# Turned-block division and moved normalisation in the first of two cross-attentions

## What was changed

In the first attention alone, the values' unused 16 columns of every head hold ones, so one matmul a head gives numerators in 16 rows and the denominator in the next 16; the even heads fill one half of the bank and the odd heads the other. VectorE then turns the bank in 32x32 blocks, takes the maximum with a tiny number, inverts 16 denominators a token row, multiplies, and turns the result back. The second attention keeps the old scheme, for which GpSimd clears the values once more. The normalised tokens of batches 4 to 7 in the first attention, and all those of `normalise_second`, are computed by ScalarE (scale and bias, the bias from GpSimd) and no longer by VectorE. The split of the first pattern blocks comes after the last step, and the transfers of mask, rotary tables, gate, `pvt` and `oiw` are issued after the first attention.

```diff
+        turned = rden = tk[:, 0:512]
+        turned4 = turned.rearrange("p (a t i) -> p a t i", a=2, i=2 * HD)
+        scaled = tk[:, 512:768]
+        den, rec = (tk[:, at:at + 16].rearrange("p (a t) -> p a t", a=2) for at in (768, 784))
...
-                        sp.dma_start(mask_w, mask_d.rearrange("p t k -> p (t k)")).then_inc(mask_in, 16)
-                        sp.dma_start(maskT_w, maskT_d).then_inc(mask_in, 16)
-                    if n == 3:
-                        sp.dma_start(ropeA, ropeA_d).then_inc(mask_in, 16)
-                        sp.dma_start(ropeB, ropeB_d).then_inc(mask_in, 16)
-                        sp.dma_start(gate, gate_d).then_inc(gate_in, 16)
-                        sp.dma_start(pvt, pv_d).then_inc(pvt_in, 16)
-                    if n == 4:
-                        sp.dma_start(oiw, oiw_d).then_inc(pvt_in, 16)
...
+            sp.dma_start(mask_w, mask_d.rearrange("p t k -> p (t k)")).then_inc(mask_in, 16)
+            sp.dma_start(maskT_w, maskT_d).then_inc(mask_in, 16)
+            sp.dma_start(ropeA, ropeA_d).then_inc(mask_in, 16)
+            sp.dma_start(ropeB, ropeB_d).then_inc(mask_in, 16)
...
+                if j == 5:
+                    sp.dma_start(gate, gate_d).then_inc(gate_in, 16)
+                    sp.dma_start(pvt, pv_d).then_inc(pvt_in, 16)
+                    sp.dma_start(oiw, oiw_d).then_inc(pvt_in, 16)
...
-                pool.wait_ge(fveps_done, k + 1)
-                pool.tensor_tensor(frstd[:, tiles(b)], fveps, mhalf, ALU.pow).then_inc(frstd_done, 1)
+                pool.tensor_tensor(fnmean, fmv[:, tiles(b), 0], minus, ALU.mult).then_inc(fveps_done, 1)
+                pool.wait_ge(fveps_done, 3 * k + 2)
+                pool.tensor_tensor(frstd[:, tiles(b)], fveps, mhalf, ALU.pow).then_inc(fveps_done, 1)
+                pool.wait_ge(fveps_done, 3 * k + 3)
+                pool.tensor_tensor(fnbias[:, tiles(b)], fnmean, frstd[:, tiles(b)], ALU.mult).then_inc(frstd_done, 1)
...
-            pool.memset(Vpad.rearrange("p b h m -> p (b h m)"), 0.0).then_inc(cleared, 1)
+            pool.memset(Vpad.rearrange("p b h m -> p (b h m)"), 1.0).then_inc(cleared, 1)
...
+            pool.wait_ge(pv_ps, 2 * B)
+            pool.memset(Vpad.rearrange("p b h m -> p (b h m)"), 0.0).then_inc(cleared, 1)
...
+            def normalise(n):
+                act.wait_ge(rstd_done, n + 1)
+                act.wait_ge(xn_done, 2 * n)
+                act.wait_ge(xt_ps, n - 1)
+                for t in range(2):
+                    act.activation(xn[:, n % 2, t, :], x_sb[:, n * 2 + t, :], ACT.Identity, bias=nbias[:, n % 2, t:t + 1],
+                                   scale=rstd[:, n % 2, t:t + 1]).then_inc(xn_done, 1)
+
+            def normalise_second(k):
+                b = k % B
+                out = xn2[:, k % 2] if k < B else xn_all[:, 2 * b:2 * b + 2, :]
+                act.wait_ge(frstd_done, k + 1)
+                if 2 <= k < B:
+                    act.wait_ge(xt2_ps, k - 1)
+                for t in range(2):
+                    at = 2 * b + t
+                    act.activation(out[:, t, :], x_sb[:, at, :], ACT.Identity, bias=fnbias[:, at:at + 1],
+                                   scale=frstd[:, at:at + 1]).then_inc(xn2_done, 1)
+
             def invert(n, c):
 
-                r = rden[:, S * c:S * c + S]
-                act.wait_ge(pv_ps, 2 * n + c + 1)
-                if n > 0:
-                    act.wait_ge(attn_done, 2 * n + c - 1)
-                act.activation(r, ps[:, PV_BANK + c, S:2 * S], ACT.Ln, bias=tiny[:, 0:1]).then_inc(ln_done, 1)
-                act.wait_ge(ln_done, 2 * n + c + 1)
-                act.activation(r, r, ACT.Exp, scale=-1.0).then_inc(rden_done, 1)
+                r, i = rden[:, S * c:S * c + S], 2 * n + c
+                act.wait_ge(pv_ps, i + 1)
+                act.wait_ge(attn_done, i - 1)
+                act.activation(r, ps[:, PV_BANK + c, S:2 * S], ACT.Ln, bias=tiny[:, 0:1]).then_inc(half_read, 1)
+                act.wait_ge(half_read, i + 1)
+                act.activation(r, r, ACT.Exp, scale=-1.0).then_inc(div_step, 1)
 
             def attend(layer):
                 lo, hi = B * layer, B * layer + B
                 for n in range(lo, hi):
-                    if n > lo:
+                    if layer == 1 and n > lo:
                         invert(n - 1, 1)
                     exponentials(n, (0, 1))
...
+                    if n + 4 < hi and layer == 0:
+                        normalise(n + 4)
+                    if n - 2 >= lo:
+                        normalise_second(n - 2)
                     if layer == 1:
                         invert(n, 0)
                     exponentials(n, (6, 7))
-                    if layer == 0:
-                        invert(n, 0)
                     if n + 3 < hi and layer == 0:
                         copy_xt(n + 3)
...
+                    act.activation(Vpad[0:SK, 2 * j:2 * j + 2].rearrange("p b h m -> p (b h) m")[:, :, 0:HD],
+                                   ps[0:SK, bank, :].rearrange("p (h m) -> p h m", m=HD), ACT.Copy).then_inc(v_raw, 1)
+                    return
...
+                    pe.wait_ge(half_read if layer == 0 else attn_done, 2 * n + c - 1)
                 elif c == 0:
                     pe.wait_ge(mT_done, n + 2)
                 if c == 1 and layer == 1 and b + 3 < B:
                     pe.wait_ge(q_pre, b + 4)
                 pe.wait_ge(v_done, 4 * layer + b // 2 + 1)
-                for den in range(2):
-                    for a in range(2):
+                for half in range(2):
+                    for a in range(2) if layer == 1 else (half,):
                         for j in range(4):
                             h = 8 * c + 2 * j + a
-                            lhsT = par[0:SK, a, :] if den else Vpad[0:SK, b, h, :]
-                            ins = mm(ps[32 * j:32 * j + 32, PV_BANK + c, S * den:S * den + S], lhsT,
-                                     PT[layer][0:SK, h, :], a == 0, a == 1)
+                            lhsT = par[0:SK, a, :] if layer == 1 and half == 1 else Vpad[0:SK, b, h, :]
+                            ins = mm(ps[32 * j:32 * j + 32, PV_BANK + c, S * half:S * half + S], lhsT,
+                                     PT[layer][0:SK, h, :], layer == 0 or a == 0, layer == 0 or a == 1)
                 ins.then_inc(pv_ps, 1)
...
             def divide(n, c):
-                dve.wait_ge(rden_done, 2 * n + c + 1)
+                i = 2 * n + c
+                if n >= B:
+                    dve.wait_ge(div_step, 3 * 2 * B + i - 2 * B + 1)
+                    dve.wait_ge(proj_ps, n)
+                    dve.tensor_tensor(attnT[:, c, :], ps[:, PV_BANK + c, 0:S], rden[:, S * c:S * c + S], ALU.mult
+                                      ).then_inc(attn_done, 1)
+                    return
+                dve.wait_ge(pv_ps, i + 1)
+                dve.transpose(turned, ps[:, PV_BANK + c, :]).then_inc(half_read, 1)
+                dve.wait_ge(half_read, i + 1)
+                dve.tensor_scalar(den, turned4[:, :, :, HD], TINY, None, ALU.max).then_inc(div_step, 1)
+                dve.wait_ge(div_step, 3 * i + 1)
+                dve.reciprocal(rec, den).then_inc(div_step, 1)
+                dve.wait_ge(div_step, 3 * i + 2)
+                dve.tensor_tensor(scaled.rearrange("p (t a d) -> p a t d", a=2, d=HD), turned4[:, :, :, 0:HD],
+                                  rec.unsqueeze(3).to_broadcast([P, 2, S // 32, HD]), ALU.mult).then_inc(div_step, 1)
+                dve.wait_ge(div_step, 3 * i + 3)
                 if n > 0:
                     dve.wait_ge(proj_ps, n)
-                dve.tensor_tensor(attnT[:, c, :], ps[:, PV_BANK + c, 0:S], rden[:, S * c:S * c + S], ALU.mult
-                                  ).then_inc(attn_done, 1)
+                dve.transpose(attnT[:, c, :], scaled).then_inc(attn_done, 1)
...
                         low_queries(n + 2)
                     if n + 2 < B:
                         maxima(n + 2, 0)
-                    if n + 4 < B:
-                        normalise(n + 4)
                     if n > 0:
                         add_projection(n - 1)
                     if n + 2 < B:
                         maxima(n + 2, 1)
                     if n > 0:
                         stats_second(n - 1)
-                    if n == B - 1:
-                        dve.wait_ge(kbr_done, B)
-                        dve.wait_ge(xt_ps, B)
-                        for s in range(2):
-                            split_patterns(0, s, None)
                     divide(n, 0)
-                    if n > 0:
-                        normalise_second(n - 1)
                     if n >= 2:
                         low_part(n - 2, R_BANK + 1)
...
             divide(7, 1)
             low_part(6, 0)
+            dve.wait_ge(kbr_done, B)
+            dve.wait_ge(xt_ps, B)
+            split_patterns(0, 0, None)
             add_projection(7)
             stats_second(7)
```

(69 more changed lines are left out.)

## The computation

```python
def _layernorm(x, axis=-1, eps=1e-05):
    m = jnp.mean(x, axis=axis, keepdims=True)
    v = jnp.var(x, axis=axis, keepdims=True)
    return (x - m) / jnp.sqrt(v + eps)

# first cross-attention: 8 batches x 256 tokens x 256, 77 context rows, 16 heads of 16
def _L0_xattn_ref(x0, x1, x2, Wq, bq, Wk, bk, Wv, bv, Wp, bp):
    q = _split_heads(x0 @ Wq.T + bq)
    k = _split_heads(x1 @ Wk.T + bk)
    v = _split_heads(x2 @ Wv.T + bv)
    dp = -SCALE * jnp.einsum('bhqd,bhkd->bhqk', q, k)
    attn = jax.nn.softmax(dp, axis=-1)
    out = jnp.einsum('bhqk,bhkd->bhqd', attn, v)
    out = out.transpose(0, 2, 1, 3).reshape(x0.shape[0], x0.shape[1], DIM)
    return out @ Wp.T + bp

x = x + jnp.tanh(g_xattn[0]) * _L0_xattn_ref(_layernorm(x, axis=-1), ctx_1024, ctx_1024, ...)
x = x + jnp.tanh(g_ffn[0]) * _L0_ffn_ref(_layernorm(x, axis=-1), ...)    # pattern activations, top-k
x = x + jnp.tanh(g_xattn[1]) * _L1_xattn_ref(_layernorm(x, axis=-1), ...)  # masked, rotary
x = x + jnp.tanh(g_ffn[1]) * _L1_ffn_ref(_layernorm(x, axis=-1), ...)      # 16 experts + shared
```

## Baseline

| | us |
|---|---|
| time, median of 3 runs | 763.3 (761.43 to 763.53) |
| the profiled execution | 764.37 |
| its span | 762.6 |
| TensorE matmul busy | 670.9 (88%) |
| TensorE weight load busy | 542.0 (71%) |
| VectorE busy | 456.3 (60%) |
| ScalarE busy | 348.5 (46%) |
| GpSimd busy | 226.6 (30%) |
| TensorE's share of the chain that ended last | 70% |

### Its profile

The page is one execution under the profiler, slowest core; times in us unless marked ns, Lnnn a source line. Parts: engine busy times, 40 slices in busy tenths (PEclk is TensorE's granted clock), DMA queues, the critical chain, the costliest instruction groups (busy, mean ns, idle before and its releaser), DMA issues.

```text
span 762.6 us, 13653 instructions
## 1 busy us (share of the span) xinstructions
PE 670.9 (88%) x5072; PEld 542.0 (71%) x5072; DVE 456.3 (60%) x919; ACT 348.5 (46%) x776; POOL 226.6 (30%) x213
## 2 busy tenths in 40 slices
PE   5799988989997867874898987999988999999998
PEld 4567765768885545552555544999976899999997
DVE  3767754511106566768688655456897877777713
ACT  2456564656663232132555645323247555566400
POOL 5744411400000230035756221000134454445500
PEclk9999997999999998997999999999999999999999
DMA  6955761391000033205767740400000566655313
GB/s 237 276 154 149 208 177 37 125 425 44 0 0 2 2 141 127 51 1 125 131 130 144 127 99 5 163 1 1 1 1 1 180 210 220 218 208 198 119 28 110
DMA packets 61349, 87.20 MB, mean 114 GB/s; under 512 B 17256, under 2 KB 50664, under 8 KB 60264
## 3 DMA queue, kind: packets, MB, share of 16 engines
q1 hardware_dynamic: 60496, 85.90, 38.0%
q10 hardware_dynamic: 800, 0.59, 0.3%
HBM read 63.54 MB, written 18.73 MB: 108 GB/s over the span
## 4 chain that ended last, share of the span: by engine, by line
PE 70%; DVE 13%; issue 8%; ACT 3%; DMA 3%; POOL 3%; ACTq 0%; SPq 0%; DVEq 0%; POOLq 0%
PE ps L1036 68%; DVE keep L1951 2%; DMA keep<-in_x 1%; DVE mcol L1766 1%; PE ps L1042 1%; DVE keep L1962 1%; DMA att<-in_wd 1%; DVE keep L1959 1%; DVE keep L1944 1%; DVE G L2163 1%; DVE mcol L1768 1%; ACT vp L744 1%; ACT big L744 1%; DVE hhi_s L2090 1%; POOL tlo L674 1%
## 5 line engine op out<-in xcount | busy, mean ns | idle before, releaser
L1036 PE MATMUL ps<-thi,whi 128*128 128x256 f32 x256 | 73.6, 288 | 4.9 <-POOL tlo L674 2.1
L1036 PE MATMUL ps<-keep 128*128 128x120 bf16 (+7 forms) x473 | 59.7, 256 | 20.4 <-DVE keep L1951 15.3
L1036 PE MATMUL ps<-thi,wlo 128*128 128x256 f32 x256 | 72.4, 283 | 0.0
L1036 PE MATMUL ps<-tlo,whi 128*128 128x256 f32 x256 | 72.4, 283 | 0.0
L840 ACT ACTIVATE ps<-ps 128x256 f32<-128x256 f32 x128 | 47.6, 372 | 38.5 <-PE ps L1036 38.5
L1036 PEld LDWEIGHTS ps<-keep 128*128 128x128 bf16 (+1 forms) x473 | 34.6, 113 | 40.7 <-DVE keep L1951 26.3
L946 ACT ACTIVATE att<-ps 128x512 f32<-128x512 f32 x48 | 28.6, 596 | 67.5 <-PE ps L1036 67.4
L545 POOL TENSOR_TENSOR kbr<-khi,keep 128x616 fp32r<-128x616 f32 x32 | 39.9, 1270 | 63.9 <-PE ps L1036 60.4
L1036 PEld LDWEIGHTS ps<-thi,whi 128*128 128x128 f32 x256 | 49.0, 191 | 6.8 <-issue 4.7
L1036 PE MATMUL ps<-xhi,phi 128*128 128x512 f32 x128 | 50.7, 396 | 2.8 <-ACT ps L840 2.8
L744 ACT ACTIVATE big<-ps 77x512 f32<-77x512 f32 x64 | 34.5, 588 | 36.5 <-PE ps L1036 35.9
(11 more groups left out here) (236 smaller groups left out, 1856.4 us busy)
## 6 DMA issues: line engine op xcount, KB each, us to landing
q_rows<-qhi SPq DMA_DIRECT2D x32, 256.0 KB, 3.0
big<-in_piw SPq DMA_DIRECT2D x4, 2048.0 KB, 12.4
qpair<-q_rows SPq DMA_DIRECT2D x8, 768.0 KB, 5.6
qhead<-q_rows SPq DMA_DIRECT2D x8, 768.0 KB, 8.1
q_rows<-qlo SPq DMA_DIRECT2D x16, 256.0 KB, 2.9
att<-in_wg SPq DMA_DIRECT2D x8, 512.0 KB, 3.7
att<-in_wu SPq DMA_DIRECT2D x8, 512.0 KB, 4.7
att<-in_wd SPq DMA_DIRECT2D x8, 512.0 KB, 5.5
```

The costliest lines, as they stand in the source:

```text
L1036: return pe.matmul(out, lhsT, rhs, start=start, stop=stop, skip_group_check=True)
```

## On the chip

Change in run time: -1.1%.

The changed kernel took 755.8 us (median of 5 runs, 753.27 to 756.32), the kernel before 763.3 us in the same comparison. The ratio is 0.9889, 95% interval 0.9858 to 0.9921: by it about 8.5 us faster, by the two medians 7.5. The profiled execution took 756.11 us with a span of 754.1 us, 8.5 us shorter than the 762.6 us before.

What follows compares the result with a forecast made beforehand. TensorE was taken to bound the first attention. Removed matmuls -15, waits +5, pattern split +1 and second attention -3 gave -12 us, so 751 us, with 743 to 759 holding it 8 times in 10.

Steps and rivals of the forecast that it cites:

- Main cause: First attention: TensorE bounds it, busy 18.83 of 20 us; removing one of two value matmul sets saves about 15 us.
- The size of the removed matmuls: First attention: 1.05 us a half less 0.1 us overlap; sixteen halves at 0.95 us, about 15 us.
- The new division on VectorE: First attention: five dependent operations, 1.8 us a half with handovers, so 3.6 us a batch in place of 0.85.
- the waits: First attention: in-order waits of the two level engines return perhaps a third of the 15 us, 5 in the sum.
- VectorE and TensorE are then level: First attention, each step: VectorE keeps 10.5 to 11.5 us of work, TensorE falls to 10.8 us.
- strongest way to a slower kernel: First attention: division nearer 3 us a half, VectorE steps over 13 us, lower TensorE clock, 768 us; chance of slower 0.08.
- four to six normalising operations a pair of batches: First attention: VectorE gives up these, 639 ns and more each, say 1.3 to 2.9 us a batch.
- The second attention: Second attention: VectorE relieved of 1.3 us a batch, worth 1 to 4 us in all, 3 in the sum.
- The moved transfers and the pattern split: Transfers off the path in both places; the split, behind the last step, costs about 1 us before the activations.

## Looking back

### Why the prediction was right, and which terms were off

The forecast was 751 us, -12 us, with 743 to 759 as its range; measured were 755.8 us and about -8.5 us.

**Main cause: right.** The prediction said that TensorE bounds the first attention and that half of its value matmuls, the ones that made the denominators, go. This is what made the kernel faster. With the value matmuls issued twice, and the new division and all moves kept, the ratio to the kernel before was 0.9971 (0.9929 to 1.0013) where the changed kernel has 0.9889 (0.9858 to 0.9921), and the steps at a granted clock of 1.00 were 12.5 us instead of 10.8 to 12.2 us. With the normalising moved and the denominators' matmuls kept, the ratio was 0.9997 with steps of 12.5 us, so relieving VectorE is worth nothing by itself.

**The size of the removed matmuls: 1 us too large.** The prediction took 0.95 us a half, from the busy time of the group. Issued twice, a half took 1.93 us, once 1.07 us: 0.86 us, or 13.8 us for 16 halves instead of 15. The first five steps bear it out. The 10 halves in them are worth 8.6 us; with a copy in place of the division these steps took 54.49 us, before the change 62.85 us, so 8.4 us less.

**The new division on VectorE: longer than was put, its price about right.** The prediction put it at 1.8 us a half. It measured 701 + 216 + 253 + 478 + 445 = 2,093 ns; the two instructions on 16 elements, thought tiny, took 216 and 253 ns. VectorE was busy 53.42 of 60 us between 40 and 100 us (42.73 before). TensorE waited for its queue in the middle steps (11.79 and 12.17 us where 11.0 us is possible) and at the end of the stage. There the trace of the changed kernel shows 3.18 us from the last value matmuls of batch 7 (119.82 + 1.07 us) to its output projection at 124.07 us:

```profile
124.07 3.78 PE L1087 MATMUL ps<-att,big 128*128 128x256 f32 x8 [1.28 <-DVE big L1833]
```

The kernel with the old inversion and multiply took 1.6 us there, the one with the copy 1.05 us. Against the copy, the division costs 56.96 - 54.49 = 2.5 us in the first five steps and 3.18 - 1.05 = 2.1 us at the end, 4.6 us together; what it costs in steps 5 and 6 can't be read, since their clocks differ. By the ratios, 0.9889 - 0.9806, it is 6.3 us, but their intervals overlap. The prediction had set 5 us for the waits, and no run shows that as too small.

The sum closes to within what is known. With -13.8 us for the matmuls and +4.6 to +6.3 us for the division it is -9.2 to -7.5 us, beside the -8.5 us found. The forecast of -12 us was too good by 3.5 us, and most of that is the 3 us that it expected in the second attention (below).

**"VectorE and TensorE are then level": right.** With the normalising put back on VectorE the kernel took 775.46 us, ratio 1.0146. The prediction's strongest way to a slower kernel, VectorE setting steps of over 13 us and the gaps lowering TensorE's clock, with 768 us, is what happened in that kernel: steps up to 16.67 us and a granted clock of 0.89 between 40 and 100 us. Its condition, a division near 3 us a half, was not met: the five instructions took 2.25 us there on average, and it was the normalising that filled VectorE. Neither half of the change works alone. The move of the normalising earns nothing; the ones beside the values would have lost 11 us without it. The prediction's own working was looser than its conclusion. It took 10.5 us of VectorE work a step from one window of 20 us; over 40 to 100 us it was 42.73 of 60 us, so 9.0 us a step of 12.6. After the change it was 10.1 us a step of 11.4, and with the normalising put back 12.4 us a step of 13.9, more than the 10.8 us that TensorE needs. Its "four to six normalising operations a pair of batches" also doesn't fit its 1.3 to 2.9 us a batch, which is four to eight a pair.

**The second attention: the term failed.** The prediction expected VectorE's relief of 1.3 us a batch there to be worth 1 to 4 us and set 3 us for it in the sum. VectorE's busy time from 340 to 440 us did fall, 76.1 to 65.3 us, but the time from the long run of the activations' matmuls to the end of the span was 762.6 - 162.69 = 599.9 us before and 754.1 - 153.41 = 600.7 us after:

```profile
162.69 67.91 PE ps L1036 x294
```

```profile
153.41 67.91 PE ps L1087 x294
```

In the kernel with the normalising back on VectorE it was 598.8 us, in the two with the old amount of value matmuls and the normalising moved 600.9 and 602.0 us. Within that spread nothing was gained behind the first attention.

**The moved transfers and the pattern split: nearly right.** Nothing waited for the transfers in either place. The split was said to cost 1 us. In the changed kernel it ended at 125.64 us, while TensorE was still in the last output projection (124.07 to 127.29 us), which the division had delayed, so nothing waited for it; with the division gone TensorE waited for it, 0.8 us.

**The clock.** By the table of steps the stage was 95.66 - 83.50 = 12.2 us shorter, more than the 8.5 us of the ratio. The clock explains most of the difference. Both profiles lost about as much to it between 100 and 132 us (0.84 granted in either), but in the changed kernel part of that falls behind the end of the table: at the lower level the last output projection held the activations back for 3.22 us (124.07 to 127.29) where it was 1.64 us before, and the first six activations' matmuls took 2.8 us where they had taken 1.6. Counted to the long run of activations, the changed kernel was 162.69 - 153.41 = 9.3 us ahead, and it lost 0.8 us of that behind it. The old amount of TensorE work took 90.83 us in an execution whose clock stayed at 1.00, so the profiled execution of the kernel before had lost 4.8 us there, about 0.5 of it in steps 0 to 4 and so not by the clock. The runs' mean granted clock was 0.963 to 0.970 for the changed kernel and mostly 0.968 to 0.975 for the one before, in another comparison. Whether the change itself lowers the clock was not settled; that it fell most in the kernel whose TensorE waited most, 0.949 to 0.954, was seen. The Trainium skill, in "TensorE: Matmul & The Clock Gate", section "What's actually happening", says that activity releases the throttle; the kernel with the normalising back agrees, the 0.83 after 120 us in the two main profiles is not explained by it alone, since the same TensorE work ran at 1.00 in the execution with only the normalising moved.

### What to carry to other kernels

Where one engine bounds a stage and a second is near it, price the work that is taken off the first and the work that is put on the second as one trade, and find the room for it first: here a move that is worth nothing by itself (ratio 0.9997) turned a loss of 1.5% into a gain of 1.1%. Price dependent VectorE instructions on a few elements at 0.2 us and more each (0.17 and 0.25 us at best here), and look at the end of the stage, where a longer chain has no other work to hide behind. Count a relief only where the engine relieved sets the time: VectorE had 10.8 us less to do in 100 us of the second attention, and nothing came of it. Compare steps in stretches of equal granted clock, and follow a gain past the end of the stage, when a few microseconds are at stake.

### What the runs showed of the hardware

- A turn in 32x32 blocks costs what an ordinary pass costs: 701 ns for 512 float32 columns from PSUM, beside 652 ns for a subtraction over as many. The Trainium skill, "Vector Engine (DVE) Microarchitecture Reference", section "The reshape front-end and per-opcode configuration", has the turn sustain one element a cycle a lane; the trace agrees in that the turn bears hardly any extra.
- Some VectorE instructions on SBUF stretch beside a large GpSimd instruction. In the kernel after:

```profile
78.78 2.41 POOL L559 TENSOR_TENSOR kbr<-khi,keep 128x616 fp32r<-128x616 f32 x2
...
80.47 0.75 DVE L1824 TENSOR_SCALAR keep<-keep 128x16 f32<-128x16 f32 x1
...
81.15 1.28 POOL L572 TENSOR_TENSOR keep<-keep,att 128x512 f32<-128x512 f32 x1
81.25 0.25 DVE L1826 RECIPROCAL keep<-keep 128x16 f32<-128x16 f32 x1
81.50 1.07 ACT L765 ACTIVATE big<-ps 77x512 f32<-77x512 f32 x2
81.54 1.17 DVE L1828 TENSOR_TENSOR keep<-keep 128x256 f32<-128x256 f32 x1
```

  The 16-element maximum took 0.75 us and the multiply 1.17 us, where the same two took 0.17 and 0.42 us one half earlier. The multiply ended 0.28 us after the GpSimd instruction beside it (82.71 and 82.43 us). In the kernel with the normalising back on VectorE, three multiplies of 1.42 to 1.44 us beside the same GpSimd line ended 0.28 to 0.29 us after it, and the 12 that met no large GpSimd instruction took 0.42 or 0.43 us. So the stretched ones look as if they waited the GpSimd instruction out. Not every instruction does: the reciprocal beside it took its usual 0.25 us, turns beside it 0.45 and 0.70 us, and GpSimd instructions on two columns stretched nothing. "GPSIMD Engine Reference" of the Trainium skill, section "Specifications", says that GpSimd shares its SBUF interface with VectorE and contends with instructions that have two SBUF inputs; the trace agrees for the multiply. That GpSimd is the cause was read from the overlap and not tried by an experiment.
- ScalarE needs 589 ns to scale and shift 256 float32 columns in SBUF. VectorE's normalising instruction took 639 ns on average in the kernel before, between 36 and 118 us, but with a median of 412 ns and up to 1.31 us; the long ones again overlap large GpSimd instructions. The move thus spares VectorE at least 0.4 us an instruction and costs ScalarE 0.59 us.
